# Loads of the expert weights and the token rows in another order, with later roundings

**Trace summary.** How to read it: one execution, slowest core, us unless ns; L and a number is a source line. 1 busy time by engine, 2 the same in 40 slices (tenths; PEclk the granted TensorE clock), 3 DMA queues, 4 the chain that set the end, 5 groups by cost and what they waited for, 6 DMA issues and landing times.

```text
span 187.1 us, 3118 instructions; the slowest of 8 cores (182.8 to 187.1 us)
## 1 busy us (share of the span) xinstructions
PE 163.2 (87%) x991; PEld 104.1 (56%) x991; DVE 112.4 (60%) x425; ACT 104.2 (56%) x203; POOL 53.9 (29%) x104
## 2 busy tenths in 40 slices
PE   6679888986499999989979889999999999999960
PEld 5478766463246655576555445655665665566520
DVE  7289788785137778677689716055554807744231
ACT  8799597461527667475445666922475446254111
POOL 7667065311344365422115433200020000200002
PEclk9999999999756999999999999999999999999997
DMA  4625934989600301100000000054300024640001
GB/s 77 164 72 134 280 91 127 279 247 294 187 0 0 89 0 60 27 0 0 0 0 4 2 0 4 31 187 129 109 0 0 0 78 149 150 136 0 0 0 56
DMA packets 8688, 14.81 MB, mean 79 GB/s; under 512 B 1680, under 2 KB 2960, under 8 KB 8416
## 3 DMA queue, kind: packets, MB, share of 16 engines
q1 hardware_dynamic: 8672, 14.61, 27.7%
HBM read 10.51 MB, written 3.70 MB: 76 GB/s over the span
## 4 chain that ended last, share of the span: by engine, by line
PE 47%; issue 15%; DMA 9%; ACT 7%; SPq 7%; DVE 5%; POOL 3%; POOLq 1%; ACTq 0%
PE ps L770 10%; PE ps L755 9%; PE ps L875 7%; DMA sbc<-w_in 7%; PE ps L858 6%; PE ps L725 5%; SPq L491 3%; SPq L514 3%; DMA stacks<-y1l 2%; ACT q_full L995 2%; ACT probs L1005 1%; POOL y1l L622 1%; DVE ps L1140 1%; PE ps L737 1%; PE ps L793 1%
## 5 line engine op out<-in xcount | busy, mean ns | idle before, releaser
L1140 DVE CUSTOM_DVE_ANT_0 ps<-ps,neg 128x512 f32<-128x512 f32 (+3 forms) x128 | 60.3, 515 | 24.8 <-PE ps L725 24.1
L1005 ACT ACTIVATE probs<-ps 128x512 f32<-128x512 f32 (+1 forms) x96 | 47.6, 530 | 25.6 <-PE ps L755 25.4
L755 PE MATMUL ps<-q_full,k_head 128*128 128x512 f32 (+3 forms) x128 | 41.4, 372 | 7.6 <-ACT probs L1005 4.4
L603 POOL TENSOR_SCALAR_AFFINE_SELECT probs<-probs 128x128 f32<-128x128 f32 x64 | 24.6, 407 | 59.8 <-ACT probs L1005 59.8
L725 PE MATMUL ps<-k_head,q_base 128*128 128x512 f32 (+3 forms) x128 | 38.2, 342 | 1.7 <-ACT k_head L1083 1.7
L755 PEld LDWEIGHTS ps<-q_full,k_head 128*128 128x128 f32 x128 | 23.8, 197 | 24.4 <-ACT probs L1005 15.7
L1045 ACT ACTIVATE hs<-ps,packed 128x512 f32<-128x512 f32 x32 | 21.9, 690 | 24.4 <-PE ps L858 24.1
L1250 DVE TENSOR_TENSOR hs<-hs,sbc 128x512 f32<-128x512 f32 x32 | 21.3, 688 | 22.5 <-DMA sbc<-shares 12.5
L875 PE MATMUL ps<-hs,w 128*128 128x512 f32 x64 | 31.9, 595 | 0.0
L770 PE MATMUL ps<-probs,v_aug 128*32 128x256 f32 (+2 forms) x384 | 27.6, 370 | 0.7 <-POOL probs L603 0.7
L725 PEld LDWEIGHTS ps<-k_head,q_base 128*128 128x128 f32 x128 | 23.1, 199 | 3.0 <-DVE q_base L1129 2.0
(11 more groups left out here) (124 smaller groups left out, 164.4 us busy)
## 6 DMA issues: line engine op xcount, KB each, us to landing
sbc<-shares SPq DMA_DIRECT2D x16, 256.0 KB, 3.4
stacks<-y1h SPq DMA_DIRECT2D x8, 256.0 KB, 3.5
k_head<-stacks SPq DMA_DIRECT2D x24, 48.0 KB
q_base<-stacks SPq DMA_DIRECT2D x24, 48.0 KB
stacks<-y1l SPq DMA_DIRECT2D x4, 256.0 KB, 3.8
w<-w_in SPq DMA_DIRECT2D x1, 1024.0 KB, 8.2
sbc<-w_in SPq DMA_DIRECT2D x1, 1024.0 KB, 12.3
wqk<-wqk_in SPq DMA_DIRECT2D x4, 128.0 KB, 4.5
```

The costliest lines, as they stand in the source:

```text
L603: G.affine_select(out=v, in_=v, compare_op=ALU.is_ge, fill=0.0, base=0, pattern=pattern, channel_multiplier=-1).then_inc(causal, 1)
L755: mm = nc.tensor.matmul(score_bank(n)[:, at:at + T - P * i], k_head[:, GH * g + j, P * i:P * i + P], q_full[:, (NG * b + g) % 2, P * i:T], ...
L1005: A(probs[:, gg % 2, j, at:at + width], score_bank(n)[:, 0:width], ACT.Exp).then_inc(exp_done, 1)
L1140: ins = V.tensor_tensor_reduce(scores, scores, neg[:, T - P * (i + 1):T], 1.0, MASKED, ALU.add, ALU.max, smax[:, GH * g + j, i:i + 1])
```

**Timings so far.**

| | before |
|---|---|
| device time, median of 3 runs (lowest to highest) | 189.23 us (187.92 to 189.74) |
| the profiled execution, its own time | 188.88 us |
| its span, slowest core (all cores) | 187.1 us, core 7 (182.8 to 187.1) |
| PE busy | 163.2 us, 87% |
| DVE, ACT, POOL busy | 112.4, 104.2, 53.9 us |
| mean granted PE clock, core 7 | 0.968 |

**Computes.**

```python
x = layernorm(x + attention(x))          # 16 batches, 512 tokens, 128 channels, 16 heads of 8
x = layernorm(x + experts(x))            # 8 experts, 256 hidden, the best 2 of 8 for each token
# attention: q, k, v = x @ W.T + b;  scores = (q @ k.T) * scale, masked in chunks of 64;
#            softmax(scores) @ v, then @ Wo.T + bo
# experts:   relu(x @ W1[e] + b1[e]) @ W2[e] + b2[e], summed with the renormalised top-2 shares
```

**Modification.** On the SP queue the first transfer at slot 6 is now `w1`. The first batch's token rows follow at slot 18, the second batch's at slot 36, `w2` at slot 44; reads of the stacked keys and queries stand between them (slots 13, 25, 37, 49). The four roundings of `w1` move from slots 24, 32, 40, 48 to 28, 36, 44, 52, each `split_low` still two slots behind its `split_high`; `residual_in` moves from slots 30 and 45 to 35 and 56.

```diff
-    put(6, "load_w2")
     put(6, "load_w1")
+    put(18, "load_x", 0)
+    put(36, "load_x", 1)
+    put(44, "load_w2")
     for i in range(W_PIECES):
-        put(24 + 8 * i, "split_high", i)
-        put(26 + 8 * i, "split_low", i)
-    put(30, "residual_in", 0)
-    put(45, "residual_in", 1)
+        put(28 + 8 * i, "split_high", i)
+        put(30 + 8 * i, "split_low", i)
+    put(35, "residual_in", 0)
+    put(56, "residual_in", 1)
...
             def load_w1():
-                sp.dma_start(x_tok[:, 0], x_in[0]).then_inc(x_loaded[0], 16)
                 sp.dma_start(w1, w1_in).then_inc(w1_loaded, 16)
-                sp.dma_start(x_tok[:, 1], x_in[1]).then_inc(x_loaded[1], 16)
+
+            def load_x(b):
+                sp.dma_start(x_tok[:, b], x_in[b]).then_inc(x_loaded[b], 16)
```

More of the change, by code:

```diff
@@ L544, in _ @@
                 read_stack(n)
-            stages = {"load_w2": load_w2, "load_w1": load_w1, "write_stack": write_stack, "read_stack": read_stack,
+            stages = {"load_w2": load_w2, "load_w1": load_w1, "load_x": load_x, "write_stack": write_stack, "read_stack": read_stack,
                       "spread": spread, "store": store}
```

**Predicted.** Attention was taken as bound by PE and its loop with ACT; removing one stretch's 8.1 us excess from the slowest core's 189.2 gave 181.1, with a little lost elsewhere 181.5 us, range 179.8 to 184.0.

**After the run.** Run time went down by 2.5%.

The changed kernel takes 183.64 us (median of 10 runs, 183.32 to 185.64); the kernel before took 188.7 us beside it (10 runs, 187.55 to 189.78). The ratio is 0.9749, 95% interval 0.9708 to 0.979: faster by 2.5%, 4.7 us of 188.7. The profiled execution took 184.44 us; its slowest core, core 5, has a span of 182.7 us, the other cores 178.9 to 181.5.

What follows compares the result with a forecast made beforehand.

Steps and rivals of the forecast that it cites:

- its sum: Whole span: core 7 187.1 - 8.1 = 179.0 us; slowest core 189.2 - 8.1 = 181.1, 181.5 with a little lost.
- The cause: Attention, slots 22 to 34: ScalarE's first w1 rounding waits 5.43 us for its load, PE stops 4.40 us; excess 8.1 us.
- The way to no gain: First w1 rounding: w1 still lands near 48.3 us, sharing bandwidth; time near 188 us; chance 0.04 for within 1%.
- its second half: At slot 28, with w1 still late: rounding waits 1.8 us, PE idles, low clock follows, time near 188 us.
- The landing: w1 load, first in line: takes at most 8.2 us, lands by 44.2; rounding at slot 28 at 46.5, over 2 us remain.
- The two parts of the loss: Slots 22 to 34: PE stall of 4.40 us, the rest clock (0.73 against 1.00); together 8.1 us.
- so the slowest should end near there: End of span: other cores waited less but were shorter, so the slowest ends near 189.2 - 8.1 = 181.1 us.
- I give little back: Token rows and w2 still issue tens of microseconds ahead of readers, ACT and POOL keep their rounding counts; little lost.

Runs made afterwards that it cites:

- the four kernels without the stall: Changed kernel (183.64 us); against the kernel before: new load order alone (183.24), later slots alone (183.64), w1 wait taken away (183.5).

**Why the prediction was nearly right, and where its sum went wrong.**

**The cause: confirmed.** The prediction said that the first rounding of w1, on ScalarE, waited for its load, that TensorE stood still behind it, and that its clock fell afterwards. The main cause of the 4.7 us is that wait. With the wait alone taken away (the roundings read a tile that had been there long before, and no load and no rounding moved) the kernel took 183.5 us, the changed kernel 183.64, the kernel before 188.1 to 188.7. The stretch of twelve slots with the rounding in it fell from 16.60 us in the mean of the cores to 10.98.

**One half would have done.** The new order of the loads alone gave 183.24 us, the later roundings and additions alone 183.64. w1 came 2.9 to 5.4 us late; the order brings it 4 to 5 us forward, the four slots put the rounding off by 3.3 us (the prediction had 4 x 0.915 = 3.7). What is left of the wait then, up to 2.0 us, is nearly absorbed: the stretch grew by at most 0.64 us, and on the core where it grew so much TensorE had also waited 0.84 us for a read of the stacked queries.

**The way to no gain: its second half did not hold.** The prediction feared that w1 would still land near 48.3 us, that the rounding in slot 28 would wait 1.8 us for it, and that the low clock would follow, near 188 us. With the loads in their old order and only the slots moved w1 landed at 45.7 to 47.6 us and the rounding waited 0.3 to 2.0 us, but the granted clock stayed 1.00 in that stretch on all eight cores and the kernel took 183.64 us.

**The landing: right.** The prediction had w1 on core 7 by 44.2 us and the rounding at 46.5. They came at 44.3 (issued 0.6 us earlier and 0.7 us longer on the way than assumed, which cancels) and 47.46, and on all cores the load landed at 40.9 to 44.5, the rounding stood at 45.4 to 47.5 and waited for nothing. The Trainium skill, "DMA: Bandwidth & Descriptors", section "Queues, rings and completion order", states that each DMA engine consumes a ring's descriptors in order. The traces are in line with it: as the second of two 1 MB loads on one queue w1 took 11.2 to 12.9 us, as the first 8.2 to 9.9.

**The two parts of the loss: right in kind.** With dummy matrix products put into TensorE's idle time in the kernel before, the wait remained (3.1 to 5.7 us), the granted clock stayed 1.00 in the stretch on all cores, and a wait of 5.67 us cost 4.70 us. In the kernel before a wait of 5.43 us cost 8.1. By the cores that kept their clock a wait of 3.4 to 5.7 us costs itself less 0.95 us, so 8.1 us were, by this estimate, about 4.5 of stall and 3.6 of low clock; in the mean of the cores 5.6 us were 3.5 and 2.1. The granted clock knew two levels here, 1.00 (2.4 GHz) and 0.50 (1.2 GHz); windows between are mixtures. On core 7 of the kernel before it stood at the lower level behind the stall, with PE busy throughout:

```profile
52.00:54.00 2.00, 2.00 (x12) 0.72 (x11) 0.49 (x2) 0.50 (x2) 1.40 (x3) 0.50 0.00 0
```

The Trainium skill, "TensorE: Matmul & The Clock Gate", Part 1, states that the clock gate is set by how busy the engine has been recently, and tables two states, 1.2 and 2.4 GHz. The run with the dummy products agrees: 1.00 in the stretch on all eight cores with the array busy, against 0.73 to 0.89 without them on 20 of the 24 cores in three profiles of the kernel before.

**The step that failed: "so the slowest should end near there".** The sum took the 8.1 us of one core off the span of the slowest and so came to 179.0 us. On that core the stretch did lose 8.1 us. But 8.1 was the largest of eight losses (3.4 to 8.1, mean 5.6), and the core was the slowest because of it: its other parts were near their shortest, 126.95 us behind the stretch where the best core had 126.90. Once the loss is gone, another core is the slowest, for another reason. 179.0 us is what the *shortest* core takes now (mean of 12 executions 178.8); the slowest takes 182.35. In the profile it was core 5, whose transfers of the experts' shares took 5 us in place of 3.5 and whose clock fell after that: 131.3 us behind the stretch. So the forecast gain, 7.7 us from 189.2 to 181.5, was half as large again as the 5.1 us between the medians, and the time came out 2.1 us above the forecast, 0.36 us inside the range's upper end. That it was no further off is in part luck: the 189.2 us that the sum began from, a median of three runs, lay 0.5 us above the median of ten.

**"I give little back": not settled.** No engine is seen to wait for the token rows or `w2` in their later places. But the changed kernel has falls of the clock behind the stretch, on 3 of 8 cores, that the profile before did not have. Two cores side by side, the end of the first batch's attention, core 3 and then core 6 of the changed kernel, at the same point of the work:

```profile
87.40:89.40 2.00, 1.07 (x7) 0.80 (x7) 1.90 (x6) 1.35 (x3) 0.77 (x2) 1.00 0.00 0
89.40:91.40 2.00, 1.60 (x9) 1.31 (x10) 1.97 (x11) 0.87 (x2) 0.24 (x1) 1.00 0.00 0
91.40:93.40 2.00, 2.00 (x17) 1.22 (x15) 1.91 (x10) 1.36 (x3) 1.10 (x4) 1.00 0.03 8
```

```profile
86.00:88.00 2.00, 1.06 (x8) 0.79 (x6) 1.87 (x6) 1.38 (x3) 0.77 (x2) 1.00 0.00 0
88.00:90.00 2.00, 1.60 (x9) 1.31 (x10) 1.97 (x11) 0.87 (x2) 0.21 (x1) 1.00 0.00 0
90.00:92.00 2.00, 2.00 (x16) 1.40 (x14) 1.90 (x10) 1.47 (x3) 0.75 (x3) 0.58 0.03 8
```

PE did the same in the first two rows of each (1.07 and 1.60 us busy, 1.06 and 1.60), then one core kept its clock and the other got 0.58. This fall costs 1.5 us (twelve slots in 12.43 us on core 6, 10.97 and 10.95 on its neighbours), and in each of the four profiles with the stall gone or nearly gone the slowest core had met a later fall of the clock. Whether the kernel before is spared some of them is open: its profiles showed them on 0, 2 and 3 of 8 cores, the four kernels without the stall on 3, 5, 6 and 4. The part behind the stretch took 127.1, 127.9 and 127.8 us in the mean of the cores in the kernel before, 127.6 to 129.0 in those four, so the first profile, on which the forecast rests, was the shortest there.

**What to carry to other kernels.**

A load that is read by a stage in the middle of a busy engine's order holds up everything behind that stage: put the load first on its queue or the stage later, either is enough if the wait falls to what the engines behind it absorb. Here waits of up to 2.0 us came with 0.64 us of loss at most, waits of 3.4 us and more cost all but 0.95 us of themselves, and on most cores a low clock on top. Find such a place by cutting the span into repeats of equal work: 10.98, 19.07, 10.98 us names both the stretch and the most that can be gained in it. When the metric is the slowest of several cores, read that loss on every core and add the spread of the rest; here the slowest core's own loss was the most extreme one, and taking it off gave the span of the shortest core, not of the slowest.

**What the runs showed of the hardware that was not expected.**

The fall of the clock is not a fixed price of a wait. In one profile of the kernel before, a wait of 2.83 us for `w1` was followed by a stretch at clock 0.78 and 15.74 us, while on four other cores, in this and another profile of that kernel, waits of 3.4 to 3.8 us left it at 1.00 and 13.4 to 13.8 us. And in the changed kernel, at the end of the first batch's attention the clock of the core shown above fell (0.58 in a window) although no single idle time of TensorE there was over 0.94 us.
